# Latent attention's scores with 64 stationary fp32 keys, and rope projected already turned

### What is the reference?

```python
q_pe = q_pe * cos4 + rotate_half(q_pe) * sin4
k_pe = k_pe * cos[None] + rotate_half(k_pe) * sin[None]
q_nope = jnp.einsum('bshd,hdc->bshc', q_nope, wkv_b[:, :NOPE])
scores = (jnp.einsum('bshc,btc->bsht', q_nope, kv) + jnp.einsum('bshr,btr->bsht', q_pe, k_pe)) / math.sqrt(QKD)
mask = jnp.where(s_idx[None, :, None, None] >= s_idx[None, None, None, :], 0.0, -jnp.inf)
scores = jax.nn.softmax(scores + mask, axis=-1)
out = jnp.einsum('bsht,btc->bshc', scores, kv)
out = jnp.einsum('bshc,hdc->bshd', out, wkv_b[:, NOPE:])
return out.reshape(bs, seq_len, H * VD) @ wo_w.T + wo_b
```

### Which lines change?

The queries are no longer split: `qT` and the keys are plain fp32. Scores have 64 keys of one batch stationary and 2 heads x 64 queries as 128 moving columns, one half of the output partitions for each batch; the rope part has 64 rows of contraction. The scores come out with keys on partitions; VectorE adds the mask on the way to SBUF, and four transposes on TensorE turn them back for the softmax. The rope projection has weights stationary and tokens moving, so that it comes out turned; VectorE multiplies it by sine and cosine (with the bias added in the same instruction), four DMAs for each unit swap the 32-row blocks of the sine product, and GpSimd adds the two. The rope rotation's other steps, the bf16 identity and the split of the keys are gone.

```diff
             def scores(g, u):
-                pe.wait_ge(s["q_lo"], 4 * (u + 1))
-                pe.wait_ge(s["qpe_done"], 2 * (u + 1))
-                pe.wait_ge(s["k_lo"], g + 1)
+                pe.wait_ge(s["q_done"], 4 * (u + 1))
+                pe.wait_ge(s["qpe_done"], u + 1)
+                pe.wait_ge(s["k_done"], g + 1)
                 pe.wait_ge(s["pT_lo"], u)
+                out = [bank[:, 0:HB // 2 * SEQ].rearrange("p (j m q) -> p j m q", j=T2, m=HU // 2) for bank in b_sT]
                 for j in range(T2):
-                    parts = b_s[j][:].rearrange("p (n x k) -> p n x k", x=2, k=SEQ)
-                    for n in range(HU):
-                        m, b = n // 2, n % 2
-                        out = parts[:, n].rearrange("p x k -> p (x k)")
-                        nope = keys_all[:, 0, j, b].rearrange("p x k -> p (x k)")
-                        rope = keys_all[:, 1, j, b].rearrange("p x k -> p (x k)")
-                        t_.matmul(out, qT_hi[:, m, 2 * j + b].rearrange("p h q -> p (h q)"), nope, start=n == 0, stop=False)
-                        t_.matmul(out, qT_lo[:, m, 2 * j + b].rearrange("p h q -> p (h q)"), nope, start=False, stop=False)
-                        t_.matmul(out, qpe[:, j, m, b].rearrange("p h q -> p (h q)"), rope, start=False, stop=False)
-                    t_.matmul(parts[:, :, 0], ident_b[:], causal[:].unsqueeze(1).broadcast_to([P, HU, SEQ]), start=False,
-                              stop=True).then_inc(s["scored"], 1)
+                    for h in range(2):
+                        for b in range(2):
+                            rows, tok = slice(SEQ * b, SEQ * b + SEQ), slice(SEQ * (2 * j + b), SEQ * (2 * j + b) + SEQ)
+                            t_.matmul(out[h][rows, j], keys_all[:, 0, j, b], qT[:, h::2, tok], start=j == 0, stop=False)
+                for j in range(T2):
+                    for h in range(2):
+                        for b in range(2):
+                            rows, of = slice(SEQ * b, SEQ * b + SEQ), slice(SEQ * h, SEQ * h + SEQ)
+                            tok = slice(SEQ * (2 * j + b), SEQ * (2 * j + b) + SEQ)
+                            mm = t_.matmul(out[h][rows, j], keys_all[of, 1, j, b], qpe[of, :, tok], start=False,
+                                            stop=j == T2 - 1)
+                mm.then_inc(s["scored"], 1)
...
+            def turn_scores(u):
+                pe.wait_ge(s["masked"], 2 * (u + 1))
+                turn(b_sc, lambda k: scT[:, P * k:P * k + P], HB // 2).then_inc(s["s_turned"], 1)
...
+            def mask(u):
+                dve.wait_ge(s["scored"], u + 1)
+                dve.wait_ge(s["s_turned"], u)
+                for h in range(2):
+                    v.tensor_tensor(scT[:].rearrange("p (n h q) -> p n h q", h=2, q=SEQ)[:, :, h],
+                                    b_sT[h][:, 0:HB // 2 * SEQ].rearrange("p (n q) -> p n q", q=SEQ),
+                                    causal[:].unsqueeze(1).broadcast_to([P, HB // 2, SEQ]), ALU.add).then_inc(s["masked"], 1)
...
             def slot(g, n, u):
...
                 if runs(g, n, 1):
                     turn_probs(u - 1)
-                if runs(g, n):
-                    turn_rope(g, u)
...
                     scores(g, u)
                     if n == 3 and has_next(g):
                         turn_keys(g + 1)
-                    if n < 3:
-                        rope_unit(g, n + 1, u + 1)
-                    elif has_next(g):
-                        rope_unit(g + 1, 0, u + 1)
+                    ahead = (g, n + 1) if n < 3 else (g + 1, 0)
+                    rope_half(*ahead, u + 1, 0)
+                    turn_scores(u)
+                    rope_half(*ahead, u + 1, 1)
```

The swap and the sum of the rope:

```diff
+            def swap(u):
+                sp.wait_ge(s["by_sin"], 2 * (u + 1))
+                sp.wait_ge(s["qpe_done"], u)
+                for quad in range(4):
+                    to, of = slice(32 * quad, 32 * quad + 32), slice(32 * (quad ^ 1), 32 * (quad ^ 1) + 32)
+                    sp.dma_start(swapped[to], by_sin[of]).then_inc(s["swapped"], 16)
...
+            def rope_add(u):
+                pool.wait_ge(s["by_cos"], 2 * (u + 1))
+                pool.wait_ge(s["swapped"], 64 * (u + 1))
+                pool.wait_ge(s["scored"], u)
+                q.tensor_tensor(qpe[:], by_cos[:], swapped[:], ALU.add).then_inc(s["qpe_done"], 1)
```

More of the change, by code:

```diff
@@ L34 @@
 HP = HEADS // 2
+VECTORS = HEADS + KQ
 INTER, NEXP = 2048, 8
@@ L685, in stage_m @@
         zT_hi, zT_lo = pair("zT", [P, KQ, T2 * P])
[L686 to L696, removed]
+        keys_all = sb("keys", [P, 2, T2, 2, SEQ])
+        qT = sb("qT", [P, HU, T2 * P])
+        qpe = sb("qpe", [P, HU // 2, T2 * P])
+        scT = sb("scT", [P, T2 * HU * SEQ])
+        cos, sin = load("cos", [P, SEQ]), load("sin", [P, SEQ])
+        by_cos = sb("by_cos", [P, HU // 2, T2 * P])
+        by_sin = sb("by_sin", [P, HU // 2, T2 * P])
+        swapped = sb("swapped", [P, HU // 2, T2 * P])
         HB = T2 * HU
@@ L709, in stage_m @@
         b_q = [b_q0, b_q1]
-        b_s = [b_s0, b_s1]
+        b_sT, b_sc = [b_s0, b_s1], b_s1
         b_w = [b_w0, b_w1]
@@ L713, in stage_m @@
         b_p = b_s0
-        b_rope = [b_t, b_s1]
         s = sem_set("x1_loaded x1_biased tables x2_stored setup consts "
-                    "zq_turned zq_hi zq_lo k_turned k_hi k_lo kv_hi kv_lo rope_made rope_read rotated rot_ready rot_hi rot_lo "
-                    "rot_turned qpe_done q_made q_hi q_lo scored copied summed maxed shifted exped added inverted normed p_turned pT_hi pT_lo "
+                    "zq_turned zq_hi zq_lo k_turned k_done kv_hi kv_lo rope_made by_sin swapped by_cos "
+                    "qpe_done q_made q_done scored masked s_turned maxed shifted exped added inverted normed p_turned pT_hi pT_lo "
                     "pv oT_hi oT_lo oT_used x2_done")
@@ L759, in store_x2, with load_x1, slot, groups @@
                 sp.dma_start(x2_t[g], x1[:]).then_inc(s["x2_stored"], 16)
-            def group(g, first=False, last=False):
-                if not last:
+            def swap(u):
[4 more added lines that the diff above has]
+                    sp.dma_start(swapped[to], by_sin[of]).then_inc(s["swapped"], 16)
+            def load_x1(g):
+                sp.dma_start(x1[:], x1_t[g]).then_inc(s["x1_loaded"], 16)
+            def slot(g, n, u, z_read):
+                swap(u)
+                if n == 0:
                     sp.wait_ge(s["kv_lo"], g + 1)
                     sp.wait_ge(s["k_turned"], g + 1)
-                    load_z(sp, g + 1)
-                if not first:
+                    if has_next(g):
+                        load_z(sp, g + 1)
+                    else:
+                        z_read()
+                if n == 2 and runs(g, n, UNITS):
                     store_x2(g - 1)
                     sp.wait_ge(s["x2_stored"], 16 * g)
[L769 to L777, removed]
+                    load_x1(g)
+            def groups(z_read):
+                load_x1(0)
+                slots(sp, lambda g, n, u: slot(g, n, u, z_read))
+            return dict(load_tables=load_tables, first_z=first_z, groups=groups, swap=swap, store_x2=store_x2)
         def gpsimd(pool):
             q = nc.gpsimd
-            q.memset(ident_b[:], 0.0).then_inc(s["setup"], 1)
             q.memset(causal[:], 0.0).then_inc(s["setup"], 1)
[L783 to L787, removed]
+            pool.wait_ge(s["setup"], 1)
             for half in range(2):
@@ L790, in gpsimd @@
                 q.affine_select(out=causal[rows], in_=causal[rows], compare_op=ALU.is_ge, fill=-BIG, base=0,
[L791 to L804, removed]
+                                pattern=[[1, SEQ]], channel_multiplier=-1).then_inc(s["consts"], 1)
+            pool.wait_ge(s["consts"], 2)
+            def rope_add(u):
[3 more added lines that the diff above has]
+                q.tensor_tensor(qpe[:], by_cos[:], swapped[:], ALU.add).then_inc(s["qpe_done"], 1)
             def bias_x1(g):
@@ L815, in slot @@
             def slot(g, n, u):
-                if runs(g, n):
-                    rotate_add(u)
                 if runs(g, n, 1):
                     norm(u - 1)
[L820 to L823, removed]
+                rope_add(u)
+                if n == 3:
+                    bias_x1(g)
             def groups():
-                pool.wait_ge(s["tables"], 32)
+                pool.wait_ge(s["tables"], 48)
                 slots(pool, slot)
-            return dict(groups=groups, rotate_add=rotate_add, norm=norm, rotate_lo=rotate_lo, bias_x1=bias_x1)
+            return dict(groups=groups, rope_add=rope_add, norm=norm, bias_x1=bias_x1)
         def scalar(act):
@@ L844, in keys @@
                 act.wait_ge(s["k_turned"], g + 1)
-                act.wait_ge(s["scored"], 8 * g)
-                a.copy(keys_hi, b_t[:].rearrange("p (n k) -> p n k", k=SEQ)).then_inc(s["k_hi"], 1)
+                act.wait_ge(s["scored"], 4 * g)
```

(138 more changed lines are left out.)

53 lines of the change are left out of this document (20 added, 33 removed).

### Where does the old version spend its time?

How to read it: one execution, slowest core, us unless ns; L and a number is a source line. 1 busy time by engine, 2 the same in 40 slices (tenths; PEclk the granted TensorE clock), 3 DMA queues, 4 the chain that set the end, 5 groups by cost and what they waited for, 6 DMA issues and landing times.

```text
span 1188.9 us, 21062 instructions
## 1 busy us (share of the span) xinstructions
PE 1148.2 (97%) x8033; PEld 1014.5 (85%) x8033; DVE 638.4 (54%) x1197; ACT 406.6 (34%) x795; POOL 360.9 (30%) x404
## 2 busy tenths in 40 slices
PE   4899999999999999999999999999999999999996
PEld 2576785899999999999999998889998989999895
DVE  1666566565566566556556556684443535445242
ACT  1555554333333333333333333451221313122130
POOL 1334371231321222132132223262332514234151
PEclk8899999999999999999999999999999999999998
DMA  9999921101001010100001002540010101001000
GB/s 356 369 421 417 385 71 37 40 2 58 2 22 35 0 57 0 40 17 22 35 0 57 0 36 69 164 160 17 20 36 1 37 0 35 18 18 37 1 19 18
DMA packets 37522, 93.02 MB, mean 78 GB/s; under 512 B 7587, under 2 KB 12086, under 8 KB 32982
## 3 DMA queue, kind: packets, MB, share of 16 engines
q1 hardware_dynamic: 37462, 92.22, 20.9%
HBM read 74.91 MB, written 17.30 MB: 78 GB/s over the span
## 4 chain that ended last, share of the span: by engine, by line
PE 92%; DVE 2%; SPq 1%; issue 1%; DMA 1%; POOL 1%; ACT 0%; DVEq 0%; POOLq 0%; ACTq 0%
PE b_z L43 6%; PE b_z L45 6%; PE b_z L44 6%; PE b_prob L43 5%; PE b_prob L45 5%; PE b_score L43 5%; PE b_prob L44 5%; PE b_score L45 5%; PE b_score L44 5%; PE b_read L43 3%; PE b_free L43 3%; PE b_read L45 3%; PE b_free L45 3%; PE b_read L44 3%; PE b_free L44 3%; PE b_z L1119 2%
## 5 line engine op out<-in xcount | busy, mean ns | idle before, releaser
L796 POOL TENSOR_TENSOR m_rot<-m_rot,m_rot_b 128x512 f32<-128x512 f32 x32 | 41.4, 1292 | 414.1 <-DVE m_rot_b L952 414.1
L1450 POOL TENSOR_TENSOR f_hT_lo<-f_h,f_hT_hi 128x512 fp32r<-128x512 f32 x64 | 89.5, 1399 | 92.2 <-ACT f_hT_hi L1493 87.2
L45 PE MATMUL b_z<-m_zT_hi,m_wq_hi 128*128 128x256 f32 x384 | 108.8, 283 | 0.0
L43 PE MATMUL b_z<-m_zT_lo,m_wq_hi 128*128 128x256 f32 x384 | 108.7, 283 | 0.0
L44 PE MATMUL b_z<-m_zT_hi,m_wq_lo 128*128 128x256 f32 x384 | 108.7, 283 | 0.0
L1549 DVE TENSOR_TENSOR f_h<-f_h 128x512 f32<-128x512 f32 x64 | 72.7, 1136 | 61.7 <-ACT f_h L1488 61.7
L922 DVE TENSOR_TENSOR m_oT_lo<-b_z,m_oT_hi 128x512 fp32r<-128x512 f32 x64 | 41.2, 686 | 68.1 <-ACT m_oT_hi L881 67.2
L958 DVE SCALAR_TENSOR_TENSOR m_qT_lo<-b_z,m_q_bias,m_qT_hi 128x256 fp32r<-128x256 f32 x128 | 56.0, 479 | 38.5 <-ACT m_qT_hi L857 37.9
L1493 ACT CAST f_hT_hi<-f_h 128x512 fp32r<-128x512 f32 x64 | 39.7, 621 | 103.4 <-DVE f_h L1549 103.4
L45 PEld LDWEIGHTS b_z<-m_zT_hi,m_wq_hi 128*128 128x128 f32 x384 | 72.8, 190 | 0.0
L44 PEld LDWEIGHTS b_z<-m_zT_hi,m_wq_lo 128*128 128x128 f32 x384 | 72.8, 190 | 0.0
(11 more groups left out here) (243 smaller groups left out, 3643.1 us busy)
## 6 DMA issues: line engine op xcount, KB each, us to landing
x_ctx_in<-ctx_rows_dram SPq DMA_DIRECT2D x16, 1024.0 KB, 9.6
x_ctxT<-ctx_turned_dram SPq DMA_DIRECT2D x15, 1024.0 KB, 9.8
z_scratch<-x_zbuf SPq DMA_DIRECT2D x16, 288.0 KB, 8.7
m_raw<-attn_raw_dram SPq DMA_DIRECT2D x6, 768.0 KB, 11.0
m_z_in<-z_scratch SPq DMA_DIRECT2D x8, 576.0 KB, 3.7
x_x_all<-x_dram SPq DMA_DIRECT2D x16, 256.0 KB, 9.8
x_scratch<-x_x_all SPq DMA_DIRECT2D x16, 256.0 KB, 9.2
m_x<-x_scratch SPq DMA_DIRECT2D x8, 512.0 KB, 3.6
```

The source lines that it names most:

```text
L43: nc.tensor.matmul(out, lh, rl, start=first, stop=False)
L45: return nc.tensor.matmul(out, lh, rh, start=False, stop=last)
L796: q.tensor_tensor(rot[:], rot[:], rot_b[:], ALU.add).then_inc(s["rot_ready"], 1)
L1450: g.tensor_tensor(hT_lo[:, 2 * n:2 * n + 2].rearrange("p m n -> p (m n)"), h[:, n % 2], hT_hi[:, 2 * n:2 * n + 2].bitcast(F32).rearrange(" ...
```

### How fast was the old version?

| | before |
|---|---|
| median of 3 runs | 1192.51 us |
| span of the profiled execution | 1188.9 us |
| TensorE busy | 1148.2 us, 97% |
| VectorE busy | 638.4 us, 54% |
| ScalarE busy | 406.6 us, 34% |
| GpSimd busy | 360.9 us, 30% |
| share of TensorE in the chain that ended last | 92% |

### Did it help?

Faster: a run takes 4.4% less time than it did.

The changed kernel takes 1140.03 us (median of 4 runs, 1137.82 to 1142.27) against 1192.55 us before (1191.86 to 1193.22): a ratio of 0.9561, 95% interval 0.9543 to 0.9579, or 52.5 us less. The forecast was 1168 us, with 1150 as its lower bound.

What follows compares the result with a forecast made beforehand. TensorE was taken as the bound: 3.65 - 0.44 - 1.9 - 0.2 - 0.2 = 0.9 us saved a unit, lowered to 0.75 us, 24 us over 32 units. That gave 1168 us, between 1150 and 1197.

Steps and rivals of the forecast that it cites:

- TensorE sets the pace and the others wait for it: Through a unit of this stage TensorE's instructions stand end to end, so the time saved goes by TensorE.
- Scores at 1.9 us plus 0.2 us for shape changes: A unit's new scores: 16 fp32 matmuls of 128 columns, 1.9 us plus some 0.2 us, replacing 2.85 us.
- A discount from 0.9 to 0.75 us a unit: Per-unit gain cut from 0.9 to 0.75 us, as loading the keys may not halve with the columns; 24 us in all.
- The strongest way to a slower kernel: Key loads pace each short fp32 record at 0.11 us; scores take 3.5 us, time near 1215 us; chance of slower 0.17.
- The rope's transposes at 0.8 us: The eight TensorE transposes of the rotated rope in each unit go, saving 0.8 us.
- Four transposes of the scores at 0.44 us: Four new TensorE transposes a unit cost 0.44 us, as those of the probabilities do.
- a wait of 0.2 us for the mask: VectorE's two mask adds, about 0.41 us each, are covered by nine rope matmuls, about 1.1 us; 0.2 us wait added.
- The swap by DMA hidden: The DMA swap in each unit has about 10 us until the next scores and VectorE gets lighter, so it costs nothing.

### Why the kernel got faster, and why the prediction was too small

The main cause: the scores' matmuls now run two and four at a time on different parts of TensorE's array. A unit's scores fell from 2.85 to 1.62 us on an engine that is 97% busy. With as many matmuls of the same size, but the nope part all on one half of the array's columns and the rope part all on one quarter of the array (the scores are then not those of the reference), the two parts took 1.89 us each instead of 1.02 and 0.60 us, and the kernel took 1205.5 us, against 1140.0 us as changed and 1192.6 us before. So the whole gain, and more, hangs on matmuls running together; the fp32 form alone would have lost time. The second cause is that eight transposes of the rope a unit are gone and four of the scores came. The traces give a unit as -1.24 us for the scores, -0.82 us for the rope's transposes, +0.34 us for the scores' transposes, +0.19 us for the rope projection cut in two and -0.04 us for the rest, -1.57 us in all; 31 such periods make 48.6 us of the 52.3 us between the spans.

The Trainium skill, page "TensorE: Matmul & The Clock Gate", section "Part 3: Packing small matmuls — row/col tiling", says that matmuls with few rows or columns can run concurrently in the array, each on a part picked by the partitions where its operands and its output start. The same page of the Trainium skill, section "Why this matters for your kernels", says that a matmul over 32 rows takes by itself the same time as one over 128 and that the gain lies in running together; the trace shows the like for 64 rows, with 1.89 us for eight matmuls over 64 rows and for eight over 128. The Trainium skill, page "FP8 and Floating Point Precision", section "TensorE Precision Notes", says that true fp32 takes four passes through the array. As an estimate by it, at one column a cycle, 4 x 128 columns at 2.4 GHz are 0.213 us; the rows show 0.22 us for each matmul when none run together, at a granted clock of 1.00, and 0.23 us for an fp32r matmul of 512 columns.

Point by point:

- That TensorE sets the pace and the others wait for it: right. Putting 48 of the 106 us of VectorE work back left the time at 1142.3 us, a ratio to the kernel before of 0.9556 against the change's 0.9561. The 54 us of ScalarE and 39 us of GpSimd were not put back; that they earned nothing is read from TensorE's own terms, which make up the whole -1.57 us.
- Scores at 1.9 us plus 0.2 us for shape changes, scaled from the cross attention's eight matmuls of 256 columns in 1.88 us: this term was mis-sized; it measured 1.62 us. The scaling with columns was right where the conditions were the same: the nope part, two at a time like those, took 1.02 us with its shape change. But it was applied to the rope part too, although that contracts over 64 rows, and the two heads' rows lie on different halves of the array; four ran at a time, and it took 0.60 us. The missing 0.48 us a unit is 15 us of the 28 us by which the forecast was too small. The trace of the kernel before had shown that halves of the rows run together too. The weighing of the values contracts over 64 rows, a batch on either half, and its matmuls of 256 columns start in pairs every 0.12 us, which is the step of a single one over 128 rows:

```profile
746.13 0.28 PE L1119 MATMUL b_z<-m_pT_hi,m_kv_lo 64*128 64x256 f32 x2
746.25 0.28 PE L1119 MATMUL b_z<-m_pT_hi,m_kv_hi 64*128 64x256 f32 x2
```

- A discount from 0.9 to 0.75 us a unit because the load of the stationary keys might not shrink with the columns: wrong. Two matmuls of 128 columns take 0.22 us where two of 256 took 0.47 us in the cross attention. That was 5 us. The strongest way to a slower kernel, 0.11 us for each short record and 3.5 us for the scores, came true only when all matmuls were put on one part of the array, where the scores took 3.78 us.
- The rope's transposes at 0.8 us: right, 0.82 us a unit.
- Four transposes of the scores at 0.44 us and a wait of 0.2 us for the mask: together 0.64 us, measured 0.53 us (0.34 us in the transposes and 0.19 us in the rope projection that they cut), some 3 us over the stage. In the unit shown VectorE ended the mask at 490.61 and TensorE's covering matmuls at 490.74; only the first unit of a group shows about 0.3 us of wait.
- The swap by DMA hidden: right. GpSimd waited 1.23 us for it in the unit shown, and its sum was ready 5 us before the scores that need it. No run took the swap out; this is read from the trace.
- Outside the 31 unit periods the changed kernel's trace is 3.7 us shorter; the forecast, which counts 32 units, has 0.75 us of this. 1.5 us come from the first unit, where 4.1 us passed between its last query matmul and its scores, with the rope's transposes in between, and 2.6 us pass now. 1.2 us more lie ahead of that, where the granted clock dipped in the one trace of the kernel before (0.94 against 1.00 from 160 to 190 us), and 1.0 us lies behind the start of the last unit's scores. Whether the change has part in that dip was not tested.

### What carries over to other kernels?

Price a small matmul by its moving columns and its passes, then divide by how many neighbours fall on other parts of the array. Count the parts for each group of matmuls: 64 stationary columns give two, 64 contraction rows on different partitions give two more. A rate that is measured on a shape with two at a time must not be carried to one with four. To test whether overlap matters, move the outputs or operands onto the same partitions; here a change of the loop order was not enough.

### What did the runs show of the hardware?

Matmuls on different parts of the array start out of the kernel's order, as the traces record them. With the batch as outermost loop the nope part took six steps of 0.22 us, where in order it would take seven. In the rope part, with batch, head and tile as its order, matmuls of both heads start within 45 ns, and eight matmuls took 0.62 us, as in the best order (0.60 us); by the rate of 0.22 us for a matmul on one part, the fifth must have started beside the first. No run shows what does the reordering. A switch of the tile shape costs about 0.1 us on TensorE: the step from nope to rope is 0.32 us where a step is 0.215 us, and with all on one part 0.53 us where a step of two matmuls is 0.44 us.
